# Two extra 512-column products a step on TensorE in a graph attention

## The edit

In each step of the attention PE makes two more matrix products, of a 128x128 bfloat16 identity with 512 columns of a constant, one ahead of the wait for the masked logits and one ahead of the wait for the one-hot rows. They write a whole PSUM bank, the one that the following transpose writes anyway; nothing reads them. To keep them off data that is still in use, the wait for the bank now stands ahead of the product, and the wait for the data behind it.

```diff
+WARM_COLS = 512
...
+    warm_row = iota_quad[:, :, :].rearrange("p w c -> p (w c)")[:, 0:WARM_COLS]
+
+    def keep_warm(e, bank):
+
+        e.matmul(bank[:, 0:WARM_COLS], ident_half[:, :], warm_row, start=True, stop=True)
+
     def attention_tensor(e, regs):
...
             if (j := due(now, 18, STEPS, 2)) is not None:
                 s = j % STEP_SLOTS
-                e.wait_ge(a_masked, j + 1)
                 if j >= LATE_BANKS:
                     e.wait_ge(a_added, j - LATE_BANKS + 1)
+                keep_warm(e, bank_all[HALF_BANKS + 1 + j % LATE_BANKS])
+                e.wait_ge(a_masked, j + 1)
                 e.transpose(turned_part(j), logit[:, s, :], ident[:, :]).then_inc(a_logit_turned)
...
             if (j := due(now, 1, STEPS, 2)) is not None:
                 s = j % STEP_SLOTS
-                e.wait_ge(a_hot, j + 1)
                 if j >= HALF_BANKS:
                     e.wait_ge(a_nodes, j - HALF_BANKS + 1)
+                keep_warm(e, bank_all[j % HALF_BANKS])
+                e.wait_ge(a_hot, j + 1)
                 e.transpose(turned_half(j), edges_hot[:, j % HOT_SLOTS, :], ident_half[:, :]).then_inc(a_turned)
```

## The computation

```python
a = hs @ Ws.T + h[dst] @ Wd.T + emb_rel[etype] @ Wr.T      # hs = h[src]
e = leaky_relu((a @ attn_fc2_w.T)[:, 0], 0.01)
m = segment_max(e, dst)
w = exp(e - m[dst])
alpha = w / segment_sum(w, dst)[dst]
agg = segment_sum(alpha[:, None] * hs, dst)
x = layernorm(x + where(deg > 0, agg, h) + h @ loop_weight)
...
```

## The kernel as it stood

| what | value |
|---|---|
| time, median of three | 11671.65 us |
| profiled execution | 11630.7 us, span 11629.0 us |
| mean granted clock of TensorE | 0.707 of full speed |
| PE busy | 8166.1 us, 70% |
| PE weight loads (beside PE) | 6043.5 us, 52% |
| DVE busy | 7561.8 us, 65% |
| ACT busy | 6558.0 us, 56% |
| GpSimd busy | 6600.9 us, 57% |
| PE's share of the chain that ended last | 37% |

### Profiler output for the unedited kernel

One profiled execution on the slowest core, in us unless ns is written; L12 is line 12 of the kernel. 1 busy time (PEld: TensorE's weight loads), 2 busy tenths in 40 slices (PEclk: granted clock), 3 DMA queues, 4 the chain that ended last, 5 costly groups with the idle time before them and its releaser, 6 DMA issues.

```text
span 11629.0 us, 177781 instructions
## 1 busy us (share of the span) xinstructions
PE 8166.1 (70%) x39083; PEld 6043.5 (52%) x39083; DVE 7561.8 (65%) x24798; ACT 6558.0 (56%) x18648; POOL 6600.9 (57%) x7636
## 2 busy tenths in 40 slices
PE   4344444444788887888877777768888888876887
PEld 4333333333455565555555555546656666654665
DVE  7666555556766675444444444557777777779999
ACT  6666666666755553000045554447777777765665
POOL 0466666664255555555545445545555555547995
PEclk7555555556899998888888888975555555557776
DMA  2322212222655555666654443121111111110000
GB/s 45 54 46 46 45 44 45 45 45 70 218 196 196 190 200 207 228 227 217 233 182 159 166 166 125 46 66 44 44 44 44 44 44 44 44 42 13 1 1 23
DMA packets 499509, 1146.59 MB, mean 99 GB/s; under 512 B 149534, under 2 KB 352994, under 8 KB 478894
## 3 DMA queue, kind: packets, MB, share of 16 engines
q0 software_dynamic: 212688, 491.92, 16.2%
q10 hardware_dynamic: 21888, 497.76, 10.9%
q1 hardware_dynamic: 263902, 145.55, 4.7%
HBM read 888.41 MB, written 252.74 MB: 98 GB/s over the span
## 4 chain that ended last, share of the span: by engine, by line
PE 37%; issue 11%; DVE 9%; POOL 8%; ACT 7%; another core or an unknown queue 6%; DVEq 1%; DMA 1%; SPq 0%; ACTq 0%; POOLq 0%
PE banks L1419 16%; POOL onehot L2202 8%; PE banks L2059 5%; PE banks L1405 4%; PE banks L2083 3%; PE banks L2069 3%; PE banks L2063 2%; DVE banks L1720 1%; ACT onehot L1034 1%; ACT keys L1734 1%; ACT keys L1732 1%; ACT onehot L1032 1%; PE banks L2076 1%; DVE step_small L2033 1%
## 5 line engine op out<-in xcount | busy, mean ns | idle before, releaser
L1020 POOL DMA_INDIRECT gather_ring<-mean_rows,step_data x1660 | 1600.5, 964 | 1100.8 <-issue 398.5
L1045 PE MATMUL banks<-gather_ring,onehot 128*128 128x130 f32 x3320 | 957.2, 453 | 1447.1 <-DVE arena L1078 706.2
L1419 PE MATMUL banks<-arena,keys 128*128 128x384 bf16 x8134 | 1726.6, 349 | 213.4 <-issue 205.0
L1419 PE MATMUL banks<-arena 128*128 128x384 bf16 x8232 | 1719.2, 346 | 182.4 <-issue 157.8
L1045 PEld LDWEIGHTS banks<-gather_ring,onehot 128*128 128x128 f32 x3320 | 802.5, 304 | 1593.0 <-issue 1157.2
L1761 POOL DMA_INDIRECT step_data<-next_rows,window_idx x992 | 943.6, 951 | 947.5 <-DVE banks L1466 423.0
L1419 PEld LDWEIGHTS banks<-arena,keys 128*128 128x128 bf16 x8134 | 1139.6, 141 | 604.5 <-issue 403.0
L1419 PEld LDWEIGHTS banks<-arena 128*128 128x128 bf16 x8232 | 1150.2, 141 | 555.4 <-issue 346.1
L1452 POOL DMA_INDIRECT step_data<-hidden,window_idx x924 | 892.5, 966 | 756.5 <-DVE banks L1466 442.2
L1983 POOL DMA_INDIRECT gather_ring<-attention_rows,step_data x834 | 788.8, 946 | 588.7 <-PE banks L2059 335.9
L1983 POOL DMA_INDIRECT keys<-attention_rows,step_data x826 | 781.2, 946 | 517.3 <-PE banks L2059 312.1
(11 more groups left out here) (316 smaller groups left out, 19762.4 us busy)
## 6 DMA issues: line engine op xcount, KB each, us to landing
keys<-count_rows ACTq DMA_DIRECT2D x48, 3136.0 KB
arena<-count_rows ACTq DMA_DIRECT2D x48, 3136.0 KB
count_rows<-arena ACTq DMA_DIRECT2D x25, 3136.0 KB
count_rows<-keys ACTq DMA_DIRECT2D x25, 3136.0 KB
gather_ring<-mean_rows,step_data POOLq DMA_INDIRECT x1660
step_data<-next_rows,window_idx POOLq DMA_INDIRECT x992
step_data<-hidden,window_idx POOLq DMA_INDIRECT x924
gather_ring<-attention_rows,step_data POOLq DMA_INDIRECT x834
```

Of the source, the lines that this page charges most:

```text
L1020: e.indirect_dma_start(ring_at(rings.slot(name, i), SUM_COLS, SUMS - 1), None, rows, bass.IndirectOffsetOnAxis(src_idx[:, i:i + 1], 0), bo ...
L1045: e.matmul(pass_bank[i % N_SUM_BANKS][:, 0:SUMS], onehot[:, i % STEP_SLOTS, :], ring_at(rings.slot(name, i), SUM_COLS, SUMS), start=True, ...
L1419: m = e.matmul(pass_bank[n % 2][:, 0:SPLIT_COLS], counts[t % 2][:, :, h], split[:, h, :], start=(h == 0), stop=(h == NODE_TILES - 1))
```

## Forecast, written ahead of the run

The prediction took DVE to pace undisturbed attention steps, with stalls making up the rest and PE's load nearly unchanged. Shorter latency was to save 1660 x 0.06 = 100 us, with 11570 us forecast, range 11300 to 11900.

## Measured

Slower: a run takes 0.51% more time than it did.

| | before | with the two products |
|---|---|---|
| time, median of 20 runs each | 11650.29 us | 11713.88 us |
| ratio, 95% interval | | 1.0051 (1.0038 to 1.0065) |
| profiled execution, its span | 11630.7 / 11629.0 us | 11699.46 / 11697.7 us |
| mean granted clock of the span | 0.707 | 0.806 |
| PE busy | 8166.1 us | 8138.3 us |

The account below looks back on a forecast made before the run.

Parts of the forecast that it names:

- The clock: In the attention, PE's granted clock rises from 0.51 to about 0.85, with PE fed even where it waits.
- The price of the products: Two added 512-column products cost PE 0.27 us each, 0.54 us per attention step, at clock 0.87.
- PE's load hardly changes: Per attention step, PE's own work shrinks from 1.15 to 0.69 us; with the products the sum is 1.23 us.
- PE doesn't bound alone: In the attention PE idles about 0.26 us a step, yet other engines also hold up the step.
- DVE sets the pace: DVE paces an undisturbed attention step of 1.15 us; the other 0.43 us of the mean step are stalls.
- Shorter latency: Attention transposes end sooner, so DVE and ACT recover sooner after a stall: 0.06 us a step, 100 us in all.
- The ways to the other side: Attention slows: clock stays 0.51, step grows 0.66 us, about 12770 us; or a milder case. Slower by over 0.3%: chance 0.33.
- the milder one: Attention clock rises to only about 0.75, products ahead of ready transposes add 0.1 us a step: 11840 us.

## Afterwards

### Why the prediction was wrong, and where it was right

The kernel was forecast 0.9% faster and became 0.51% slower (0.38 to 0.65%). Two things make that up. The higher clock gave almost nothing back, since the time in which PE multiplies isn't on the path that sets the end. And with the products there are more long stops in which results that the trace records as made by PE don't reach the other engines; in the measured kernel they are as long in all as the loss.

**The clock: right in direction, short in size.** It was forecast to rise from 0.51 to about 0.85, and rose to 0.97.

**The price of the products: right in kind, too high.** They were put at 0.27 us each, from a stage taken to consist of 384-column products. Only 977 of its 1149 products have 384 or 392 columns, the others have 128 or 256, so the mean of 0.20 us wasn't the price of a 384-column one. In the timeline a product starts at 10366.37 and the transpose behind it at 10366.58, which is 0.21 us. The Trainium skill, "TensorE: Matmul & The Clock Gate", section "Wait — 56ns, not 53.3ns?", gives N / 2.4 GHz plus about 2.5 ns from start to start for back-to-back products at the upper clock, by which 512 columns are estimated at 0.216 us; this trace agrees.

**PE's load hardly changes: right.** The shorter transposes were to pay for the products. PE was busy 2005.4 / 1514 = 1.32 us a step before and 1927.4 / 1481 = 1.30 after.

**PE doesn't bound alone: right, and stronger than said.** With every product doubled, 1024 more columns a step or 0.43 us of PE, PE was busy 94% at the full clock and the kernel took 11692 us in one run, 0.3% more than without products on the same chip (11653 us), where the two products made once cost 0.5%. Halving the products to 256 columns each left the loss at 0.45%. So the time in which PE multiplies isn't on the path that sets the end. This is the main reason why a clock nearly twice as high brought nothing, and it is shown.

**DVE sets the pace: half right.** It was read off one undisturbed step of 1.15 us. With DVE's addition shortened from 351 to 216 ns the fastest steps fell from 1.11 to 0.98 us, but the kernel stayed where it was, ratio 1.0012 (0.9998 to 1.0027). The mean step of 1.585 us isn't made of such steps: in the kernel before 352 of 1659 took 1.12 us or less.

**Shorter latency gives 0.06 us a step back, 100 us in all: this is the step that failed.** PE's transposes of the masked logits did become shorter, 448 to 313 ns, and DVE's wait ahead of its addition fell by 0.048 us a step. But the wait ahead of its maximum grew by 0.085 us, and the mean step rose from 1.585 to 1.621 us. With the long stops described below taken out of both traces, the attention is 9 us shorter, or 21 us if stops of 0.8 us and more are taken out. By this estimate the shorter latency gave 10 to 20 us where 100 us were forecast, and the stops outweighed it. The estimate of 0.06 us was never tied to a wait in the rows.

**Where the loss lies: in long stops, which the prediction left out.** A long stop is here a stretch of over 1.2 us of the attention in which neither DVE nor ACT runs an operation. The kernel before has 2, the kernel with the two products 46, mostly of 1.4 to 1.75 us. In nearly all of these 46 the trace records PE's work as made, but no signal of PE until the end of the stop, where mostly five come within 0.4 us. The rows below the first compare traces from one chip each; the first compares the two measured kernels:

| what is compared | attention longer by | long stops longer by |
|---|---|---|
| two products of 512 columns, with the kernel before | 59.2 us | 67.8 us |
| two of 256 columns, with the waits swapped and no product | 47.8 us | 51.8 us |
| one of 512 columns ahead of the masked logits, with the same | 37.4 us | 37.2 us |
| each of the two products made twice, with the same | 35.1 us | 12.6 us |
| two of 512 columns with row positions loaded 16 at a time, with such loads and no product | 49.0 us | 57.5 us |

In four of the five the stops are the size of the loss; with the products doubled they are a third of it. The bound of 1.2 us is a choice: with 0.8 us the second column is 80.0, 65.1, 53.7, -7.8 and 54.4 us, which says the same of the four and leaves the doubled products unexplained.

**The ways to the other side were the wrong ones.** One was that the clock stays low and the products cost their full time, the milder one that the clock rises to only 0.75 and the products stand ahead of ready transposes for 0.1 us a step. The loss of 0.59% is there with products of 16 columns at a clock of 0.53, and the swap of the waits alone changes nothing (1.0003). So neither the clock nor the length of the products makes the loss, but that they are there: 0.40% for one with 512 columns ahead of the masked logits, 0.65% for one ahead of the one-hot rows, with intervals that overlap.

**What stays open.** What holds PE's signals back in a long stop isn't settled, nor why a product brings such stops almost whatever its length. Stops of this length don't explain every case: with the product ahead of the one-hot rows alone there are 9, 13.6 us in all, in a kernel that is 75 us slower by the medians, and the wait ahead of the maximum is 16.5 us. With two products of 16 columns there are 28, 44.6 us in all, of 73 us. The kernel before wasn't traced on that chip, so these two can't be compared wait by wait. Whether a product has to stand ahead of a wait, or whether any further instruction and weight load on PE costs the same, wasn't tried. What paces the mean step isn't settled either: PE's columns and DVE's addition were excluded one by one, and the run meant for the register loads didn't shorten them.

### What to carry to other kernels

A clock that rises is worth something only where PE's own time is on the path. Before filling PE's idle time, double the work of PE at one place: if the kernel doesn't get slower, a faster PE won't make it faster. And before a change of some hundredths of a microsecond a step is explained, the idle time should be split by length: here the mean wait of one DVE operation grew by 0.085 us a step, and more than half of it (80.5 us of 139.3 us in 1481 steps) were 60 waits of up to 1.8 us whose releaser the profile can't name. In a mean a few dozen long stops look like a small cost of every step.

### What the runs showed of the hardware

- A load of row positions into registers grew almost in proportion: 0.595 us for 8 and 1.09 us for 16 on DVE (0.59 and 1.105 on PE, 0.546 and 1.02 on ACT), so about (1.09 - 0.595) / 8 = 0.06 us for each further register. The Trainium skill, "DMA: Bandwidth & Descriptors", section "Latency and other measured facts", puts the floor of a `tensor_load` at about 600 ns and speaks of unrolling to amortize it; the 8-register load agrees with that figure, and going from 8 to 16 registers a load saved 8% of the load time.
- PE at 84% busy had the lower clock (0.51), while 27% more products in less busy time, 80%, gave 0.97. Here the busy share alone doesn't tell the clock.
- With the doubled products the mask operation on DVE took 345 ns on average, where it took 295 ns in the kernel before and 301 ns with the products made once. From the groups of the doubled kernel, 8000:10300:

```profile
L2040 DVE TENSOR_SCALAR keys<-keys,small 128x128 f32<-128x128 bf16 x1430 | 493.3, 345 | 0.1
```
